# A first stage whose jobs are put in another order on four engines, with the PSUM pair of each job from a table

## The chip, the cores and the metric

The kernel runs on one core of one Trainium2 chip. The metric is the device time of one execution in microseconds, taken as the median of several runs. Lower is better.

## What is computed

There are 32 batches of 128 x 1024 values. The first half of the work is a linear cross-attention with a residual, the second a mixture of 64 experts of rank 16, again with a residual. Biases and shapes are cut here.

```python
def attention(x, context, Wq, Wkv, Wout, b_out, g):      # per batch: 128 channels x 1024 positions
    q = Wq @ x
    k, v = split(Wkv @ context)                          # 8 heads of 64 each
    q = softmax(q, over the 64 channels of a head) * 64 ** -0.5
    k = softmax(k, over the 1024 positions)
    ctx = einsum('hdn,hen->hde', k, v)
    out = Wout @ einsum('hde,hdn->hen', ctx, q) + b_out
    return (out - mean) * rsqrt(var + 1e-05) * g         # over the channels

def experts(x, A, B, Wr):                                # per row of 1024
    gates = softmax of the 16 largest of x @ Wr.T, zero elsewhere
    return 2.0 * einsum('nkr,kdr->nd', einsum('nd,krd->nkr', x, A) * gates, B)

x = x + attention(layernorm(x), ctx_4096, ...)
x = x + experts(layernorm(x), ...)
```

## The kernel before

All matrix products are made in split precision: each operand is held as a high and a low part in fp32r, and `split_products` (lines 50 to 54) makes three matmuls of it. The high part is written by ScalarE (a copy or an activation), the low part, the difference, by VectorE where the source is in PSUM and by GpSimd where it is in SBUF.

The first stage (lines 70 to 77 and each engine's `step`) is a software pipeline over the batches. In step s the queries (Q, four jobs) and the keys (K, four jobs) of batch s are projected and its context is turned (C); the exponentials of the keys of batch s - 1 are turned (KT, four jobs) and multiplied with the turned context (`add_weighted`, AW below, four jobs), the sum is folded with the weights (M), the normalised queries are turned (QT, four jobs) and multiplied with the folded matrix (`add_output`, AO, four jobs, the last of them one step later), and the input x of batch s + 1 is normalised (X). `DELAY` (line 74) holds by how many steps each kind lags. Steps 4 to 29 run in a loop of two steps a turn, the others (-1 to 3 and 30 to 33) are written out with `edge` set, where jobs that don't exist are left out. Step 32 is special on TensorE, VectorE and ScalarE (`last_step`): there the weights of the second stage are turned in between (`turn_a`, `weight_hi`, `weight_lo`), in the slots of the K, Q and C jobs named in `PLACES`.

PSUM has four pairs of banks. Pair 3 is the accumulator of AW and AO. The other three serve the 18 jobs of `RING` (line 70), whose order is also that of the jobs in TensorE's queue. The pair of a job is its place in `RING` modulo `SLOTS` = 3 (`slot`, line 227). Before it writes, TensorE waits in `wait_slot` (line 240) until the job that had the pair before it has been read: with three pairs in turn that is the job three places earlier in the ring. Which semaphore says so is in `slot_read` (line 224): for K jobs the exponential on ScalarE, for Q jobs the subtraction of the maximum on VectorE, for KT the copy on ScalarE, for C, M and QT the low part on VectorE.

The order on each engine is written out by hand in its `step`, and each engine works strictly in that order. The chains through a step are these:

- Q job: `max_queries`, `shift_queries` (VectorE), `exp_queries` (ScalarE), `sum_queries`, `invert_sums` (VectorE), `norm_queries` (GpSimd, line 513). All four must be done ahead of QT0.
- K job: `min_keys` (VectorE, line 906), `exp_keys` (ScalarE, line 642, an activation with an accumulator read). All four must be done ahead of the next step's KT0.
- KT job: `keys_copy`, `keys_hi` (ScalarE), `keys_lo` (GpSimd, line 517), then AW. `keys_hi` i waits until AW i - 2 is done, since its target has two buffers.
- AW3, `weighted_hi` (ScalarE), `weighted_lo` (VectorE), M, `folded_hi` (ScalarE), `folded_lo` (VectorE, line 937), then AO.
- QT job: `query_hi` (ScalarE, line 631), `query_lo` (VectorE, line 877), AO.
- x: `stats_x`, `mean_x` (VectorE, its last instruction writes the variance, line 921), `rstd_x` (GpSimd, line 492), `norm_x`, `x_hi` (ScalarE), `x_lo` (GpSimd), then the next step's Q0.
- AO3 of the step before last, `output` (ScalarE), then AW0, which overwrites the accumulator.

TensorE's order in a step before the change is KT0, Q0, KT1, AO3, K0, KT2, Q1, AW0, KT3, AW1, K1, Q2, QT0, AW2, AW3, K2, M0, QT1, Q3, QT2, AO0, K3, AO1, QT3, C0, AO2.

The second stage (`mix_step`, from about 1100 us on) isn't touched.

Of the kernel before, what the change touches and what calls it, by code (L numbers as in the profile page):

```python
# [72 lines left out]
SLOTS = 3  # L73
# [6 lines left out]
A_JOBS = 1 + KCH  # L80
# [10 lines left out]
def xattn_ffn(nc, x, context, Wq, Wkv, Wout, b_out, g, A, B, Wr, out):  # L91
# [4 lines left out]
    with ExitStack() as ctx:  # L96
# [130 lines left out]
        def slot(job):  # L227
            return ps[:, RING.index(job) % SLOTS]
# [4 lines left out]
        acc = ps[:, SLOTS]  # L233
# [90 lines left out]
        def weight_slot(n):  # L324

            pair = RING.index(PLACES[n]) % SLOTS if n < A_JOBS else (3, 0)[(n - A_JOBS) % 2]
            width = EXPERTS if n == 0 else P
            return ps[:, pair].rearrange("p a (b c) -> p (a b) c", c=P)[:, :, 0:width]
# [158 lines left out]
        def _(pool):  # L487
# [81 lines left out]
            def step(s, par, edge):  # L569
                X_, K, Q, C, KT, M, QT, O = (on(k, s, edge) for k in STAGES)  # L570
                if KT:
                    keys_lo(s - 1, 0)
                    keys_lo(s - 1, 1)
                    norm_queries(s - 1, 1 - par, 3)
# [4 lines left out]
                if edge and s == LAST:  # L579
                    invert_blocks(0)  # L580
# [4 lines left out]
                if X_ and edge and s == FIRST_STEP:  # L585
                    rstd_x(0)
                    x_lo(0, 0)
                    context_lo(0, 0)
                elif X_:
                    rstd_x(s + 1)  # L590
                    context_hi(s + 1, 1 - par)
                if Q:
                    norm_queries(s, par, 0)
                if edge and s == LAST:
                    scale_blocks(0)
                if X_ and not (edge and s == FIRST_STEP):
                    context_lo(s + 1, 1 - par)
                    x_lo(s + 1, 1 - par)
                if Q:
                    norm_queries(s, par, 1)  # L600
                    norm_queries(s, par, 2)
# [13 lines left out]
        def _(act):  # L615
# [46 lines left out]
            def folded_hi(b):  # L662
                act.wait_ge(m_made, b + 1)
                wait_for(act, o_part, 4 * b)
                for h in range(2):
                    r = slice(h * DH, (h + 1) * DH)
                    act.copy(m_hi[r, :, :], folded[r, :, h, :]).then_inc(m_hi_ready, 1)  # L667

            def norm_x(b, p):

                act.wait_ge(x_mean_ready, b + 1)
                act.activation(neg_mean[:, :], mv[:, 0:1], ACT.Copy, bias=0.0, scale=-1.0).then_inc(neg_mean_ready, 1)
                act.wait_ge(rstd_ready, b + 1)
                act.wait_ge(neg_mean_ready, b + 1)
                act.activation(shift[:, :], rstd[:, :], ACT.Copy, bias=0.0, scale=neg_mean[:, 0:1]).then_inc(shift_ready, 1)
                act.wait_ge(shift_ready, b + 1)
# [77 lines left out]
            def last_step(s, par):  # L754
# [20 lines left out]
                folded_hi(LAST)  # L775
# [10 lines left out]
            def step(s, par, edge):  # L786
# [12 lines left out]
                if O:  # L799
                    output(s - 2, par)  # L800
                if Q:
                    exp_queries(s, par, 0)
                if K:
                    exp_keys(s, par, 0)
                if KT:
                    keys_copy(s - 1, 2)
                    keys_hi(s - 1, 2)
                    keys_copy(s - 1, 3)
                    keys_hi(s - 1, 3)
                if edge and s == LAST:  # L810
                    square_rows(0)
                if K:
                    exp_keys(s, par, 1)
                if QT:
                    query_hi(s - 1, 1 - par, 0)
                if Q:
                    exp_queries(s, par, 1)
                if KT:
                    weighted_hi(s - 1)
                if K:  # L820
                    exp_keys(s, par, 2)
                if M:
                    folded_hi(s - 1)
                if QT:
                    query_hi(s - 1, 1 - par, 1)
                if Q:
# [3 lines left out]
                if X_:  # L830
                    norm_x(s + 1, 1 - par)
                    x_hi(s + 1, 1 - par)
                if QT:
# [5 lines left out]
                if Q:  # L839
# [663 lines left out]
```

## Time and profile before

| | us |
|---|---|
| median of 3 runs | 1877.52 (1876.82 to 1877.67) |
| profiled execution, its own time | 1879.68 |
| span of the profiled execution | 1878.0 |
| TensorE busy (share of the span) | 1810.4 (96%) |
| VectorE busy | 1482.9 (79%) |
| GpSimd busy | 1137.8 (61%) |
| ScalarE busy | 1036.7 (55%) |

The 1.7 us between the span and the execution's own time lie outside the recorded instructions. PE is TensorE's matmuls, PEld its weight loads, DVE VectorE, ACT ScalarE, POOL GpSimd. A busy engine isn't one at its peak: the ends of matmuls are modelled and overlap the next ones, so that only the distance from start to start tells how long a matmul holds the engine. The mean granted clock of TensorE over the span is 0.991 of full speed. The first stage takes about 1100 us of the span, the second the rest.

### The profile page before, as it was taken

The page shows a single profiled execution, that of the slowest core. Times are in us where ns is not written, and L with a number is a line of the kernel's source. Part 1 is how long each engine was busy: PE and PEld are TensorE (multiplying, and loading weights), DVE is VectorE, ACT ScalarE, POOL GpSimd, SP SyncE. Part 2 cuts the span into 40 slices and gives each one's busy share as a digit, 9 for nine tenths or more (in the row PEclk, how much of TensorE's full clock was granted, in tenths as well). Part 3 has the DMA queues.
Part 4 walks back from the last instruction along what each step waited for, and adds up shares of the span by engine and source line. Part 5 has one row for each costly group of instructions (what it writes and reads, how often), then busy time and mean ns, then how long its engine had stood idle before and what let it go on. Part 6 is the DMA issues. An engine that isn't in the chain of part 4 may idle for free.

```text
span 1878.0 us, 28175 instructions
## 1 busy us (share of the span) xinstructions
PE 1810.4 (96%) x9820; PEld 1558.6 (83%) x9820; DVE 1482.9 (79%) x1983; ACT 1036.7 (55%) x1267; POOL 1137.8 (61%) x552
## 2 busy tenths in 40 slices
PE   5999999999999999999999988999999999999998
PEld 3778888887887888788787777999999999999997
DVE  5988889888889888888888976777777777776751
ACT  3878787887878878787887852222222222222210
POOL 3767667676766767666676754555555555555541
PEclk9999999999999999999999998999999999999999
DMA  4112122121212112222222355444444444444431
GB/s 130 49 59 85 59 73 65 58 78 59 84 59 72 59 59 84 59 74 69 68 63 63 123 167 164 158 157 157 156 156 156 163 159 158 159 162 162 165 125 67
DMA packets 156651, 199.12 MB, mean 106 GB/s; under 512 B 75904, under 2 KB 118528, under 8 KB 156608
## 3 DMA queue, kind: packets, MB, share of 16 engines
q1 hardware_dynamic: 142960, 174.95, 28.5%
q0 software_dynamic: 4608, 16.78, 2.9%
q10 hardware_dynamic: 9040, 6.82, 1.3%
q8 instruction: 26, 0.43, 0.1%
q14 instruction: 17, 0.14, 0.0%
HBM read 131.40 MB, written 71.30 MB: 108 GB/s over the span
## 4 chain that ended last, share of the span: by engine, by line
PE 77%; DVE 9%; issue 8%; ACT 5%; DMA 1%; SPq 0%; ACTq 0%; POOL 0%; POOLq 0%; DVEq 0%
PE ps L52 23%; PE ps L54 22%; PE ps L53 22%; PE ps L1268 6%; PE ps L1258 3%; DVE k_min L906 2%; ACT ek L642 2%; DVE ql L877 2%; DVE m_lo L937 1%; DVE q_sum L897 1%; ACT m_hi L667 1%; ACT xn L678 1%; ACT qh L631 1%; DMA g<-in_L_xattn_g 0%; DMA work<-x_turn 0%
## 5 line engine op out<-in xcount | busy, mean ns | idle before, releaser
L513 POOL TENSOR_TENSOR eq<-eq,q_inv 128x1024 f32<-128x1024 f32 x128 | 242.7, 1906 | 133.9 <-DVE q_inv L902 133.9
L517 POOL TENSOR_TENSOR kT_lo<-kT,kT_hi 128x1024 fp32r<-128x1024 f32 x128 | 304.8, 2405 | 2.9 <-ACT kT_hi L624 2.8
L538 POOL TENSOR_TENSOR xT_lo<-work,xT_hi 128x1024 fp32r<-128x1024 f32 x32 | 76.5, 2390 | 302.3 <-ACT xT_hi L716 302.3
L52 PE MATMUL ps<-w_ra_hi,xT_hi 128*128 128x384 f32 (+1 forms) x768 | 251.3, 327 | 0.0
L53 PE MATMUL ps<-w_ra_lo,xT_hi 128*128 128x384 f32 (+1 forms) x768 | 250.9, 327 | 0.0
L54 PE MATMUL ps<-w_ra_hi,xT_lo 128*128 128x384 f32 (+1 forms) x768 | 250.7, 326 | 0.0
L642 ACT ACTIVATE ek<-ps,k_min 128x1024 f32<-128x1024 f32 x128 | 142.4, 1112 | 119.3 <-DVE k_min L906 119.2
L52 PE MATMUL ps<-w_b_hi,hT_hi 128*128 128x512 f32 x512 | 203.0, 396 | 3.6 <-POOL hT_lo L543 3.6
L54 PE MATMUL ps<-w_b_hi,hT_lo 128*128 128x512 f32 x512 | 201.0, 393 | 0.0
L53 PE MATMUL ps<-w_b_lo,hT_hi 128*128 128x512 f32 x512 | 200.5, 392 | 0.0
L906 DVE TENSOR_REDUCE k_min<-ps 128x1 f32<-128x1024 f32 x128 | 156.3, 1221 | 36.8 <-PE ps L54 35.2
L528 POOL TENSOR_TENSOR rstd_c<-var_c,minus_half 128x32 f32<-128x32 f32 x32 | 173.5, 5422 | 9.2 <-DVE var_c L972 9.2
L507 POOL TENSOR_TENSOR xn_lo<-xn,xn_hi 128x1024 fp32r<-128x1024 f32 x32 | 76.5, 2390 | 166.0 <-ACT xn_hi L684 166.0
L885 DVE TENSOR_REDUCE q_max<-ps 128x16 f32<-128x1024 f32 x128 | 156.0, 1219 | 19.4 <-PE ps L54 15.2
L631 ACT ACTIVATE qh<-ps,k_inv 128x1024 fp32r<-128x1024 f32 x128 | 142.6, 1114 | 48.5 <-PE ps L54 44.3
L877 DVE SCALAR_TENSOR_TENSOR ql<-ps,k_inv,qh 128x1024 fp32r<-128x1024 f32 x128 | 163.4, 1276 | 3.0 <-ACT qh L631 2.0
L891 DVE TENSOR_TENSOR eq<-ps,q_max 128x1024 f32<-128x1024 f32 x128 | 155.8, 1218 | 2.2
L897 DVE TENSOR_REDUCE q_sum<-eq 128x16 f32<-128x1024 f32 x128 | 154.7, 1209 | 1.0
L705 ACT ACTIVATE ps<-o_blk 128x1024 f32<-128x1024 f32 x29 | 29.8, 1029 | 213.1 <-DVE o_blk L962 213.1
L1268 PEld LDWEIGHTS ps<-ident,ek 128*128 128x128 f32 x1024 | 117.1, 141 | 35.1 <-ACT ek L642 18.2
L52 PEld LDWEIGHTS ps<-w_ra_hi,xT_hi 128*128 128x128 f32 x768 | 144.8, 189 | 1.2
L53 PEld LDWEIGHTS ps<-w_ra_lo,xT_hi 128*128 128x128 f32 x768 | 144.7, 188 | 1.2
(142 smaller groups left out, 4777.9 us busy)
## 6 DMA issues: line engine op xcount, KB each, us to landing
x_sb<-in_x SPq DMA_DIRECT2D x64, 512.0 KB, 4.4
ctx_hi<-in_ctx POOLq DMA_DIRECT2D x32, 512.0 KB, 3.6
ctx_sb<-in_ctx SPq DMA_DIRECT2D x32, 512.0 KB, 3.4
attention_out<-o_sb SPq DMA_DIRECT2D x32, 512.0 KB, 2.6
o_sb<-attention_out SPq DMA_DIRECT2D x32, 512.0 KB, 4.7
x_turn<-x_blk SPq DMA_DIRECT2D x32, 512.0 KB, 2.6
work<-x_turn SPq DMA_DIRECT2D x128, 128.0 KB, 2.8
h_turn<-h_blk SPq DMA_DIRECT2D x32, 512.0 KB, 3.4
```

Of the source, the lines that this page charges most:

```text
L52: pe.matmul(out, stat_hi, mov_hi, start=first, stop=False)
L53: pe.matmul(out, stat_hi, mov_lo, start=False, stop=False)
L54: return pe.matmul(out, stat_lo, mov_hi, start=False, stop=last)
L513: pool.tensor_tensor(v, v, per_row(q_inv[:, i, :], 2 * HEADS, DH), ALU.mult).then_inc(q_normed, 1)
L517: pool.tensor_tensor(kT_lo[:, i % 2, :, :], kT[:, i % 2, :, :], kT_hi[:, i % 2, :, :].bitcast(F32), ALU.subtract).then_inc(kT_lo_ready, 1)
L528: pool.tensor_tensor(rstd_c[:, :], var_c[:, :], w["minus_half"][:, 0:1].broadcast_to([P, NBLK]), ALU.pow).then_inc(rstd_c_ready, 1)
L631: act.activation(q_hi[:, j % 2, :], flat(f"QT{j}"), ACT.Copy, bias=0.0, scale=k_inv[:, p, j:j + 1]).then_inc(q_hi_ready, 1)
L642: act.activation(ek[p][:, i, :], flat(f"K{i}"), ACT.Exp, bias=k_min[:, p, i:i + 1], scale=-1.0, accum_out=k_sum[:, p, i:i + 1]).then_inc(k ...
L877: dve.scalar_tensor_tensor(out=q_lo[:, j % 2, :], in0=flat(f"QT{j}"), scalar=k_inv[:, p, j:j + 1], in1=q_hi[:, j % 2, :].bitcast(F32), op0 ...
L897: dve.tensor_reduce(q_sum[:, i, :], v, X, ALU.add).then_inc(q_summed, 1)
L906: dve.tensor_reduce(k_min[:, p, i:i + 1], flat(f"K{i}"), X, ALU.min).then_inc(k_min_ready, 1)
L1268: last = pe.transpose(out[:, n, j * P:(j + 1) * P], ek[1 - par][:, j, c:c + P], ident[:, :])
```

## The change

The pair of each job now stands in a table, `PAIR`, in place of the ring's modulo, and `wait_slot` looks backward for the last job with the same pair. `RING` itself is unchanged. In the table KT2 takes pair 2 (it was 1), Q1 pair 1 (2), KT3 pair 2 (0), K1 pair 0 (1), Q2 pair 1 (2) and QT0 pair 2 (0); the other twelve keep theirs. So seven jobs wait for another job than before: KT2 for KT1 (it was Q0), Q1 for Q0 (KT1), KT3 for KT2 (K0), K1 for K0 (KT2), K2 for Q2 (K1), M0 for QT0 (Q2), QT1 for K1 (QT0). The weights of the second stage follow their places to the new pairs.

TensorE: AW0 stands before Q1, AW1 before KT3, AO1 before K3. The new order is KT0, Q0, KT1, AO3, K0, KT2, AW0, Q1, AW1, KT3, K1, Q2, QT0, AW2, AW3, K2, M0, QT1, Q3, QT2, AO0, AO1, K3, QT3, C0, AO2.

ScalarE and VectorE: `norm_x` is cut in three functions and `folded_hi` and `folded_lo` take one half each; the instructions are the same. ScalarE's new order in a step: the copies and high parts of KT0 and KT1, output, those of KT2, expQ0, expK0, those of KT3, negated mean, expK1, shift, query_hi 0, weighted_hi, expQ1, expK2, folded_hi twice, query_hi 1, norm_x, expQ2, query_hi 2, x_hi, expQ3, query_hi 3, expK3, context_turned_hi. VectorE's: stats_x 0, invert_keys, maxQ0, stats_x 1, shiftQ0, minK0, sumQ3 of the batch before, mean_x, maxQ1, invert_sums 3, shiftQ1, sumQ0, minK1, maxQ2, shiftQ2, invert_sums 0, query_lo 0, weighted_lo, minK2, sumQ1, folded_lo twice, invert_sums 1, query_lo 1, maxQ3, shiftQ3, query_lo 2, minK3, sumQ2, query_lo 3, invert_sums 2, context_turned_lo. GpSimd's: keys_lo 0 and 1, rstd_x, keys_lo 2, norm_queries 3 of the batch before, keys_lo 3, the context's DMA, norm_queries 0, context_lo, norm_queries 1, x_lo, norm_queries 2.

The diff, cut to its core:

```diff
-SLOTS = 3
+PAIR = dict(zip(RING, (0, 1, 2, 0, 2, 1, 2, 0, 1, 2, 1, 2, 0, 1, 2, 0, 1, 2)))
...
         def slot(job):
-            return ps[:, RING.index(job) % SLOTS]
+            return ps[:, PAIR[job]]
...
             while True:
-                n -= SLOTS
+                n -= 1
                 if n < 0:
                     n, back = n + len(RING), back + 1
+                if PAIR[RING[n]] != PAIR[job]:
+                    continue
...
@@ GpSimd, step @@
+                    if KT:
+                        keys_lo(s - 1, 0)
+                        keys_lo(s - 1, 1)
+                    if X_:
+                        rstd_x(s + 1)
+                    if KT:
+                        keys_lo(s - 1, 2)
+                        norm_queries(s - 1, 1 - par, 3)
                     if edge and s == BATCHES:
                         invert_rows(0)
-                    keys_lo(s - 1, 2)
-                    keys_lo(s - 1, 3)
+                    if KT:
+                        keys_lo(s - 1, 3)
...
@@ ScalarE, step @@
+                if KT:
+                    keys_copy(s - 1, 2)
+                    keys_hi(s - 1, 2)
                 if Q:
                     exp_queries(s, par, 0)
                 if K:
                     exp_keys(s, par, 0)
...
                 if X_:
-                    norm_x(s + 1, 1 - par)
                     x_hi(s + 1, 1 - par)
+                if Q:
+                    exp_queries(s, par, 3)
                 if QT:
                     query_hi(s - 1, 1 - par, 3)
                 if K:
                     exp_keys(s, par, 3)
                 if C:
                     context_turned_hi(s)
-                if Q:
-                    exp_queries(s, par, 3)
...
@@ VectorE, step @@
                 if Q:
-                    invert_sums(s, 0)
+                    sum_queries(s, par, 1)
                 if M:
-                    folded_lo(s - 1)
-                if Q:
-                    sum_queries(s, par, 1)
+                    folded_lo(s - 1, 0)
+                    folded_lo(s - 1, 1)
+                if Q:
+                    invert_sums(s, 1)
                 if QT:
                     query_lo(s - 1, 1 - par, 1)
...
@@ TensorE, step @@
                 if KT:
                     turn_keys(s, par, 2, edge)
+                    add_weighted(s - 1, 0)
                 if Q:
                     queries(s, par, 1, edge)
                 if KT:
-                    add_weighted(s - 1, 0)
+                    add_weighted(s - 1, 1)
                     turn_keys(s, par, 3, edge)
-                    add_weighted(s - 1, 1)
...
                     add_output(s - 1, 0)
+                    add_output(s - 1, 1)
                 if K:
                     keys(s, par, 3, edge)
                 if QT:
-                    add_output(s - 1, 1)
                     turn_query(s, par, 3, edge)
```

## Rows read from the trace of the kernel before

**Rows 1.** Busy by window, one step: stretch, length, busy of each engine, clock, DMA

```profile
441.04:474.07 33.03, 32.41 (x181) 26.73 (x181) 29.23 (x34) 26.83 (x34) 22.97 (x13) 1.00 0.22 66
```

**Rows 2.** Timeline of TensorE in that step: start, duration, engine, line, operation

```profile
441.04 1.06 PE L1268 MATMUL ps<-ident,ek 128*128 128x128 f32 x8 [0.16 <-ACT ek L642]
...
449.23 0.39 PE L52 MATMUL ps<-kT_hi,cT_hi 128*128 128x512 f32 x1
...
450.60 1.03 PE L1268 MATMUL ps<-ident,ek 128*128 128x128 f32 x8
451.38 0.48 PE L52 MATMUL ps<-kT_hi,cT_hi 128*128 128x512 f32 x1
...
452.84 0.39 PE L52 MATMUL ps<-ctx_hi,wk_hi 128*128 128x512 f32 x1
...
460.34 0.39 PE L54 MATMUL ps<-ctx_hi,wk_lo 128*128 128x512 f32 x1
...
465.20 1.09 PE L1258 MATMUL ps<-ident,eq 128*128 128x128 f32 x8 [0.25 <-DVE m_lo L937]
466.04 0.48 PE L52 MATMUL ps<-qh,m_hi 128*128 128x512 f32 x1
...
467.76 0.50 PE L52 MATMUL ps<-ctx_hi,wk_hi 128*128 128x512 f32 x1
...
469.25 0.40 PE L52 MATMUL ps<-qh,m_hi 128*128 128x512 f32 x1
...
470.64 1.03 PE L1258 MATMUL ps<-ident,eq 128*128 128x128 f32 x8
471.51 1.04 PE L1276 MATMUL ps<-ident,ctx_sb 128*128 128x128 f32 x8
...
474.07 1.07 PE L1268 MATMUL ps<-ident,ek 128*128 128x128 f32 x8
```

**Rows 3.** The same timeline, VectorE

```profile
460.77 1.23 DVE L906 TENSOR_REDUCE k_min<-ps 128x1 f32<-128x1024 f32 x1
...
463.73 1.41 DVE L937 TENSOR_TENSOR m_lo<-ps,m_hi 64x512 fp32r<-64x512 f32 x2 [1.58 <-ACT m_hi L667]
465.17 1.22 DVE L897 TENSOR_REDUCE q_sum<-eq 128x16 f32<-128x1024 f32 x1
466.43 1.28 DVE L877 SCALAR_TENSOR_TENSOR ql<-ps,k_inv,qh 128x1024 fp32r<-128x1024 f32 x1
```

**Rows 4.** The same timeline, ScalarE

```profile
447.66 1.05 ACT L637 ACTIVATE eq<-eq 128x1024 f32<-128x1024 f32 x1
448.61 1.11 ACT L642 ACTIVATE ek<-ps,k_min 128x1024 f32<-128x1024 f32 x1
...
450.85 1.05 ACT L624 CAST kT_hi<-kT 128x1024 fp32r<-128x1024 f32 x1
...
471.71 1.12 ACT L631 ACTIVATE qh<-ps,k_inv 128x1024 fp32r<-128x1024 f32 x1
...
473.73 0.20 ACT L642 ACTIVATION_READ_ACCUMULATOR ek<-ps,k_min 128x1 f32 x1
```

**Rows 5.** The same timeline, GpSimd, in the step after it

```profile
478.70 4.77 POOL L517 TENSOR_TENSOR kT_lo<-kT,kT_hi 128x1024 fp32r<-128x1024 f32 x2
483.41 1.92 POOL L513 TENSOR_TENSOR eq<-eq,q_inv 128x1024 f32<-128x1024 f32 x1
...
490.68 0.57 POOL L492 TENSOR_TENSOR rstd<-veps,minus_half 128x1 f32<-128x1 f32 x1 [0.63 <-DVE veps L921]
```

**Rows 6.** Timeline of TensorE in steps 1 and 32

```profile
50.70 1.09 PE L1268 MATMUL ps<-ident,ek 128*128 128x128 f32 x8 [1.10 <-DVE eq L891]
...
1080.16 1.63 PE L1268 MATMUL ps<-ident,ek 128*128 128x128 f32 x8 [2.37 <-DVE w_ra_lo L948]
```

**Rows 7.** Timeline of VectorE and of GpSimd in step 32, side by side

```profile
1082.29 1.84 DVE L1054 SCALAR_TENSOR_TENSOR shift<-mv,rstd 128x1 f32<-128x1 f32 x1
...
1081.73 2.38 POOL L517 TENSOR_TENSOR kT_lo<-kT,kT_hi 128x1024 fp32r<-128x1024 f32 x1
```

More of the change, by code:

```diff
@@ L324, in weight_slot @@
         def weight_slot(n):
-            pair = RING.index(PLACES[n]) % SLOTS if n < A_JOBS else (3, 0)[(n - A_JOBS) % 2]
+            pair = PAIR[PLACES[n]] if n < A_JOBS else (3, 0)[(n - A_JOBS) % 2]
             width = EXPERTS if n == 0 else P
@@ L570, in step @@
                 X_, K, Q, C, KT, M, QT, O = (on(k, s, edge) for k in STAGES)
[L571 to L574, printed above, removed]
+                if edge and s == FIRST_STEP:
+                    rstd_x(0)
+                    x_lo(0, 0)
+                    context_lo(0, 0)
+                else:
+                    if KT:
[6 more added lines that the diff above has]
+                        norm_queries(s - 1, 1 - par, 3)
                     if edge and s == BATCHES:
                         invert_rows(0)
-                    keys_lo(s - 1, 2)
-                    keys_lo(s - 1, 3)
-                if edge and s == LAST:
-                    invert_blocks(0)
+                    if KT:
+                        keys_lo(s - 1, 3)
+                    if edge and s == LAST:
+                        invert_blocks(0)
+                    if X_:
+                        context_hi(s + 1, 1 - par)
+                    if Q:
+                        norm_queries(s, par, 0)
+                    if edge and s == LAST:
+                        scale_blocks(0)
+                    if X_:
+                        context_lo(s + 1, 1 - par)
+                    if Q:
+                        norm_queries(s, par, 1)
+                    if X_:
+                        x_lo(s + 1, 1 - par)
+                    if Q:
+                        norm_queries(s, par, 2)
                 if edge and s == BATCHES:
@@ L584, in step @@
                     rows_lo(0)
[L585 to L591, printed above, removed]
-                if Q:
[L593 to L598, printed above, removed]
-                if Q:
-                    norm_queries(s, par, 1)
-                    norm_queries(s, par, 2)
             context_hi(0, 0)
@@ L660, in weighted_hi, with folded_hi, negate_mean, shift_x @@
                 act.copy(t_hi[:, :], acc[:, 0]).then_inc(t_hi_ready, 1)
-            def folded_hi(b):
+            def folded_hi(b, h):
+                r = slice(h * DH, (h + 1) * DH)
                 act.wait_ge(m_made, b + 1)
                 wait_for(act, o_part, 4 * b)
[L665 to L669, printed above, removed]
+                act.copy(m_hi[r, :, :], folded[r, :, h, :]).then_inc(m_hi_ready, 1)
+            def negate_mean(b):
                 act.wait_ge(x_mean_ready, b + 1)
                 act.activation(neg_mean[:, :], mv[:, 0:1], ACT.Copy, bias=0.0, scale=-1.0).then_inc(neg_mean_ready, 1)
+            def shift_x(b):
                 act.wait_ge(rstd_ready, b + 1)
@@ L822, in step @@
                 if M:
-                    folded_hi(s - 1)
+                    folded_hi(s - 1, 0)
+                    folded_hi(s - 1, 1)
                 if QT:
                     query_hi(s - 1, 1 - par, 1)
+                if X_:
+                    norm_x(s + 1, 1 - par)
                 if Q:
@@ L931, in weighted_lo, with folded_lo @@
                 dve.tensor_tensor(t_lo[:, :], acc[:, 0], t_hi[:, :].bitcast(F32), ALU.subtract).then_inc(t_lo_ready, 1)
-            def folded_lo(b):
-                for h in range(2):
-                    r = slice(h * DH, (h + 1) * DH)
-                    dve.wait_ge(m_hi_ready, 2 * b + h + 1)
-                    dve.tensor_tensor(m_lo[r, :, :], folded[r, :, h, :], m_hi[r, :, :].bitcast(F32),
-                                      ALU.subtract).then_inc(m_lo_ready, 1)
+            def folded_lo(b, h):
+                r = slice(h * DH, (h + 1) * DH)
+                dve.wait_ge(m_hi_ready, 2 * b + h + 1)
+                dve.tensor_tensor(m_lo[r, :, :], folded[r, :, h, :], m_hi[r, :, :].bitcast(F32),
+                                  ALU.subtract).then_inc(m_lo_ready, 1)
             def context_turned_lo(b):
@@ L1136, in step @@
                                              op0=ALU.mult, op1=ALU.subtract).then_inc(z_lo_ready, 1)
+                if X_:
+                    stats_x(s + 1, 1 - par, 0)
+                if QT:
+                    invert_keys(s - 1, 1 - par)
                 if Q:
                     max_queries(s, 0)
+                if X_:
+                    stats_x(s + 1, 1 - par, 1)
+                if Q:
                     shift_queries(s, par, 0)
```

41 lines of the change are left out of this document (20 added, 21 removed).

## The prediction

> **What bounds the kernel now.** I read the busy table by window first. In one step of the first stage's loop TensorE is busy 32.41 us of 33.03 at a granted clock of 1.00, VectorE 29.23, ScalarE 26.83, GpSimd 22.97 [rows 1]. So TensorE sets the time, but busy hides small waits, because the end of a matmul is modelled. The second view is TensorE's timeline, read from start to start [rows 2]. One job of the ring is a block: six matmuls of 512 columns, or eight transposes. From the rows at 449.23, 450.60, 451.38 and 452.84: six matmuls behind matmuls take 1.37 us, eight transposes 0.78 (0.80 elsewhere), six matmuls behind transposes 1.46. Every block that takes longer holds a wait. Adding the 26 blocks of a step at these lengths gives about 31.4 us; the step is 33.03 (KT0 at 441.04 and at 474.07). About 1.6 us of a step are therefore waits, and nothing that reorders work can give more than that. The step occurs 30 times between KT0 of step 2 and KT0 of step 32, so the ceiling is 48 us.
>
> **Where the 1.6 us are.** (a) Between the end of K2 and QT2: K2's last matmul starts at 460.34, so K2 ends at 460.57 (0.23 later, as in a run of matmuls), and QT2 starts at 465.20: 4.63 us, for M0, QT1 and Q3 with some 3.8 us of work. The chain is minimum of K2 (DVE 460.77), exponential, m_hi, m_lo (DVE 463.73 to 465.14), QT2 [rows 2, 3]: about 0.85 us. (b) K3: QT2 and AO0 (add_output 0) end at 466.04 + 1.46 = 467.50, K3 starts at 467.76, 0.26 late, as it waits for q_lo 1 (DVE 466.43 to 467.71), which stands behind a q_sum (465.17). Starting cold, K3 then takes 469.25 - 467.76 = 1.49 and not 1.37. Together 0.38 [rows 2, 3]. (c) From QT3 (470.64) to KT0 (474.07) are 3.43 us for 0.80 + 0.80 + 1.46 = 3.06 us of work: 0.37, of which C0 is 0.07 late (471.51) and KT0 0.30, as it waits for the exponential of K3 with its accumulator read (ends 473.93) [rows 2, 4].
>
> **What the change does to them.** Every instruction stays; none is added or removed, and no duration changes. I laid the new queues out against each other, t = 0 at KT0's start, with the block lengths above and, for the other engines, start-to-start 1.13 to 1.25 on VectorE, 0.95 to 1.05 on ScalarE (eq at 447.66, ek at 448.61), and on GpSimd 2.36 for a keys_lo (two from 478.70 to 483.41), 1.86 for a norm_queries (483.41) and 0.6 for rstd (490.68) [rows 3 to 5]. A handover from TensorE takes 0.20 (460.57 to 460.77) to 0.25 (AW0's end 450.60 to kT_hi 450.85), one back 0.06 to 0.14 (465.14 to 465.20; 473.93 to 474.07) [rows 2 to 4].
>
> The chain (a) stays whole. AW3, K2, M0, QT1, Q3, QT2 follow each other as before; Q3 waits for K2's exponential and QT2 for m_lo as before; expQ1 goes before expK2, where ScalarE is idle; q_sum 1 now stands ahead of m_lo, where VectorE waited for m_hi anyway. Gain 0: it keeps its 4.63 us.
>
> The wait (b) goes. AO1 now stands between AO0 and K3, and q_lo 1 follows m_lo with only a 0.24 us reciprocal between. It ends 1.6 us behind m_lo; AO1 needs it 2.3 us behind (0.84 for QT2, 1.46 for AO0), K3 3.7. Gain 0.38 per step. The cover is 0.7 us.
>
> The wait (c) almost stays. QT3 ends 0.80 after its start; then 0.20 to 0.25 handover, 2.22 for query_hi 3, the exponential and its read (471.71 to 473.93), 0.14 back: 3.36 to 3.41 instead of 3.43, because x_hi no longer delays query_hi 3 [rows 4]. K3 now stands one block (1.37) closer to KT0, but its minimum (0.20 + 1.23 behind K3's end) is done before query_hi 3 is, so it costs nothing. Gain 0.02 to 0.07; I take 0.05.
>
> New waits, one by one, with their slack. AW0 comes before Q1 and needs output (s-2) copied: ScalarE does it 0.2 us earlier than needed, since expQ3 has left the head of the step. KT2, KT3, K2 and M0 now sit on the same pair as the job two before; their readers finish 1.6, 3.0, 0.9 and 1 us or more ahead. K1 is the tight one: its pair 0 was K0's, and expK0 now stands behind keys_hi 2, which waits for AW0, and expQ0. From AW0's end: 0.25 handover, 0.95 and 0.95 for keys_hi 2 and expQ0, 1.20 for the exponential of 1.10 and what its read of 0.20 adds, 0.14 back, 3.49; TensorE meanwhile does Q1, AW1, KT3: 1.37 + 1.37 + 0.78 = 3.52 [rows 2, 4]. Slack 0.03 (0.11 with the short handover): I take 0, and 0.25 as its upper bound (0.13 late and a cold start of 0.12 as K3's). Below nothing it can't go.
>
> GpSimd: rstd moves ahead of keys_lo 2 and normQ3, and the context's DMA issue ahead of normQ0. keys_lo 1 ends at 7.9, the variance comes at 9.0 (VectorE: minK0 6.1, q_sum 3 7.3, mean 8.6), rstd to 9.6, keys_lo 2 to 12.0, normQ3 to 13.8 (QT0 needs it at 14.6), keys_lo 3 14.05 to 16.4 (AW3 needs it at 16.8). The DMA issue, at 16.5, is behind all of them; its data is needed a quarter of a step later than it lands, and SP's queue is untouched. So all hidden, with 0.7 and 0.4 us of slack; uncovered they would cost what they lack, one for one.
>
> Sum for a step: 0.38 + 0.05 = 0.43 (0.15 with K1's bound, and 0.45 at best); 30 steps: 12.9 us (4.5 to 13.5).
>
> **The edges.** Step 0 has only K and Q jobs, and the new table puts all eight on pairs 0 and 1: Q1 waits for Q0, K2 for Q2. Laid out in the same way, Q3 starts 0.6 later. Step 1 gains it back: KT2 waited 1.10 us for Q0's subtraction (50.70) [rows 6] and now waits only for KT1's copy. Together -1 to +1; I take -0.5. Step 31 has two extra VectorE operations (block_rows, sum_squares), each about a q_sum (1.22) [rows 3], in front of Q2's subtraction, for which K2 now waits on its pair: it cost nothing there before; slack 0.9 against 2.4 less what VectorE idles, about +0.7 (0 to +1.5). Step 32: KT3 waited 2.37 us for a weight job's lower half (1080.16) and is now free of it [rows 6], but the same step's mean scaling then waits for a later rstd2, as invert_rows moved behind normQ3, so what is won is lost again: 0 (-2 to +1).
>
> In that last step shift_rows took 1.84 us on VectorE and ended when GpSimd's keys_lo did (1081.73 to 1084.11) [rows 7]: the two engines exclude each other there. If the new shift_rows starts just behind keys_lo 3's start, it waits to its end, 2.4 us, which is the +1 above. The Trainium skill, page "SBUF — State Buffer", section "Who interferes with whom", says that VectorE's second port pair is shared with GpSimd, locked for a whole instruction, and used by tensor_scalar in its fast modes and by operations with two SBUF inputs. By that rule the small variance operation of every step, a tensor_scalar too, could be blocked by keys_lo, which the change moves closer to it; the trace agrees for shift_rows, with its 1.84 us. That is the slow rival below.
>
> **Sum.** Profiled execution 1879.68: -12.9 - 0.5 + 0.7 + 0 = 1867.0. The median of the runs, 1877.52, lies 2.2 below the profiled one; so 1864.8.
>
> **The rivals.** First, K1: its wait comes out late by 0.1 to 0.13 and restarts cold. For it: slack 0.03 by one reading. Against: 0.11 by the other. 30 x 0.25 back: 1872.3. Second, the change moves nothing: expK3 is late on ScalarE, where expQ3 and x_hi now stand between query_hi 2 and query_hi 3 (slack 0.4), and what K3 gains KT0 loses. For it: (c) is what ends the step. Against: ScalarE is then 0.4 us early. Time 1877.7. Third, slower: keys_lo 1 still runs when VectorE reaches the variance operation at t = 8.8, and blocks it as shift_rows was blocked [rows 7]. Nothing on GpSimd can pass rstd, so with E the end of keys_lo 1, rstd ends at E + 0.7, keys_lo 2 at E + 3.1, normQ3 at E + 5.0, against QT0 at 14.6: it costs from E = 9.6 and makes the kernel slower from E = 10.0. I have E = 7.9. If one more keys_lo (2.36) stood before it, E = 10.25, 0.7 late less 0.43 won: +8 us, 1885.5. Before, this operation ran behind all four keys_lo.
>
> **How the numbers follow.** Forecast 0.68 (1861 to 1869), K1's wait 0.13, no change 0.11, slower 0.08. The range leaves out the last two: 1861 to 1873. A measurement of this kernel can tell about 0.2% (3.8 us) from no change; so faster 0.81, same 0.11, slower 0.08.
>
> **What would show it.** In the new trace the distance of two KT0 should be 32.60; K3 should follow AO1 without a gap and take 1.37; K2's end to QT2 should again be 4.63, QT3 to KT0 3.36 to 3.41. A gap ahead of K1 with ek as releaser means the first rival, one ahead of QT0 with GpSimd's eq as releaser, or a variance operation over 1 us long, the third. I am wrong if the period is above 32.8 or below 32.4: below would mean that chain (a) is shorter, which I hold fixed.

## The result, and the profile after

| | before | after |
|---|---|---|
| median of 10 runs each, us | 1877.74 (1876.82 to 1878.93) | 1871.59 (1868.91 to 1875.38) |
| profiled execution, its own time | 1879.68 | 1875.38 |
| span of the profiled execution | 1878.0 | 1873.7 |

The changed kernel takes 0.9969 of the time before (95% interval 0.996 to 0.9978): 6.15 us less, where 12.7 were forecast. The time lies inside the forecast range; the size of the gain is half of what was expected. The execution that was profiled is the slowest of the ten after, so its trace is compared with a second one below.

Busy by window, one step of the loop, from KT0 to KT0 (length; busy of PE, PEld, DVE, ACT, POOL; clock; DMA share; GB/s), answers to [rows 1]:

```profile
438.27:470.96 32.69, 32.19 (x180) 26.79 (x181) 29.19 (x34) 26.94 (x34) 22.98 (x12) 1.00 0.23 68
```

TensorE is busy 32.19 us instead of 32.41, the other engines as before, and the step is 0.34 shorter. TensorE's timeline of that step (start, duration, engine, line, operation, and in brackets a wait with its releaser) answers to [rows 2]:

```profile
438.27 1.06 PE L1288 MATMUL ps<-ident,ek 128*128 128x128 f32 x8
...
449.19 1.04 PE L1288 MATMUL ps<-ident,ek 128*128 128x128 f32 x8
449.98 0.47 PE L52 MATMUL ps<-ctx_hi,wk_hi 128*128 128x512 f32 x1
...
457.63 0.39 PE L54 MATMUL ps<-ctx_hi,wk_lo 128*128 128x512 f32 x1
...
462.48 1.09 PE L1278 MATMUL ps<-ident,eq 128*128 128x128 f32 x8 [0.25 <-DVE m_lo L954]
463.33 0.48 PE L52 MATMUL ps<-qh,m_hi 128*128 128x512 f32 x1
...
464.81 0.39 PE L52 MATMUL ps<-qh,m_hi 128*128 128x512 f32 x1
...
466.17 0.39 PE L52 MATMUL ps<-ctx_hi,wk_hi 128*128 128x512 f32 x1
...
467.54 1.04 PE L1278 MATMUL ps<-ident,eq 128*128 128x128 f32 x8
468.41 1.04 PE L1296 MATMUL ps<-ident,ctx_sb 128*128 128x128 f32 x8
...
470.96 1.06 PE L1288 MATMUL ps<-ident,ek 128*128 128x128 f32 x8
```

Chain (a): K2 ends at 457.63 + 0.23 = 457.86, QT2 starts at 462.48, 4.62 us as before. Wait (b) is gone: AO0 463.33, AO1 464.81, K3 466.17 and QT3 467.54 follow each other in 1.48, 1.36 and 1.37. K1 (449.98) is 0.79 behind KT3, without a wait. Chain (c) from QT3 (467.54) to KT0 (470.96) is still 3.42. ScalarE and VectorE at the same places, answering to [rows 4] and [rows 3]:

```profile
449.63 0.19 ACT L650 ACTIVATION_READ_ACCUMULATOR ek<-ps,k_min 128x1 f32 x1
...
468.61 1.12 ACT L639 ACTIVATE qh<-ps,k_inv 128x1024 fp32r<-128x1024 f32 x1 [0.54 <-PE ps L1278]
469.62 1.11 ACT L650 ACTIVATE ek<-ps,k_min 128x1024 f32<-128x1024 f32 x1
470.62 0.20 ACT L650 ACTIVATION_READ_ACCUMULATOR ek<-ps,k_min 128x1 f32 x1
```

```profile
447.10 0.15 DVE L939 TENSOR_SCALAR veps<-mv 128x1 f32<-128x1 f32 x1
...
461.02 1.41 DVE L954 TENSOR_TENSOR m_lo<-ps,m_hi 64x512 fp32r<-64x512 f32 x2 [0.61 <-ACT m_hi L674]
462.46 0.25 DVE L920 RECIPROCAL q_inv<-q_sum 128x16 f32<-128x16 f32 x1
462.77 1.28 DVE L895 SCALAR_TENSOR_TENSOR ql<-ps,k_inv,qh 128x1024 fp32r<-128x1024 f32 x1
```

GpSimd, answering to [rows 5]:

```profile
441.63 4.76 POOL L519 TENSOR_TENSOR kT_lo<-kT,kT_hi 128x1024 fp32r<-128x1024 f32 x2 [0.90 <-ACT kT_hi L632]
447.33 0.56 POOL L494 TENSOR_TENSOR rstd<-veps,minus_half 128x1 f32<-128x1 f32 x1 [0.95 <-DVE veps L939]
```

expK0's read, which K1's pair waits for, ends at 449.82, 0.16 ahead of K1. q_lo 1 follows m_lo, and no longer stands behind a q_sum. query_hi 3 now waits for QT3, 0.54 us: ScalarE was ready early. keys_lo 1 has ended (446.39) when the variance operation starts (447.10, 0.15 us long), so nothing blocks it.

**Where the time went.** I cut each trace at the first matmul of M0 in every step. The 29 intervals between M0 of step 1 and of step 30, the one into step 31, the one into step 32, what lies ahead of the first and what follows the last:

| us | start, to M0(1) | mean of 29 | into 31 | into 32 | rest |
|---|---|---|---|---|---|
| before | 64.66 | 33.017 | 33.72 | 37.15 | 784.98 |
| after | 66.21 | 32.661 | 34.42 | 37.81 | 788.09 |

Profiled against profiled the gain is 4.3: the loop gives 29 x 0.356 = 10.3, and the start takes back 1.55, step 31 0.70, step 32 0.66 and what follows 3.1. Cut into its parts, the step before has means of 4.33 (M0 to QT2), 5.43 (QT2 to QT3), 3.43 (QT3 to KT0) and 19.82 (KT0 to M0); after, 4.33, 5.05, 3.43 and 19.85. So QT2 to QT3, where (b) stood, is shorter by exactly 0.38, and QT3 to KT0, where (c) stands, by nothing. Each of these numbers is from one trace, and the stretches outside the loop differ between traces of the same code, as the last experiment shows.

The edges of the changed kernel, TensorE in step 0, step 31 and step 32; the row at 51.01 is KT2 of step 1 and answers to [rows 6]:

```profile
32.93 0.80 PE L52 MATMUL ps<-ctx_hi,wk_hi 128*128 128x512 f32 x1 [3.01 <-DVE eq L909]
...
38.41 0.80 PE L52 MATMUL ps<-wq_hi,xn_hi 128*128 128x512 f32 x1 [2.55 <-ACT ek L650]
...
51.01 1.09 PE L1288 MATMUL ps<-ident,ek 128*128 128x128 f32 x8
...
1043.08 0.38 PE L1362 MATMUL ps<-sq_part,row_mean 128*128 128x32 f32 x2 [1.32 <-DVE sq_part L983]
...
1069.13 1.09 PE L1288 MATMUL ps<-ident,ek 128*128 128x128 f32 x8
...
1075.40 1.06 PE L1278 MATMUL ps<-ident,eq 128*128 128x128 f32 x8 [1.32 <-POOL eq L515]
...
1083.99 1.97 PE L1342 MATMUL ps<-ident,hg 128*128 128x128 f32 x8 [2.83 <-DVE w_ra_lo L965]
```

In step 0, K2 (32.93) waits 3.01 us for Q2's subtraction on its new pair. In step 31 it is the row-mean matmul of `average(0)` that waits, 1.32 us, for a sum of squares; before, it waited 0.29 there. VectorE gets to the sum of squares later because it waits for Q1, which now stands one block later on TensorE. In step 32 KT3's wait of [rows 6] is gone (1069.13), but three others stand behind it. VectorE and GpSimd there, answering to [rows 7]:

```profile
1075.79 2.34 DVE L1071 SCALAR_TENSOR_TENSOR shift<-mv,rstd 128x1 f32<-128x1 f32 x1 [2.88 <-POOL rstd L525]
1078.05 1.21 DVE L983 TENSOR_REDUCE sq_part<-sq_sb 128x32 f32<-128x1024 f32 x1
1079.18 1.21 DVE L965 TENSOR_TENSOR w_ra_lo<-ps,w_ra_hi 128x1024 fp32r<-128x1024 f32 x1
```

```profile
1075.22 0.53 POOL L525 TENSOR_TENSOR rstd<-veps,minus_half 128x1 f32<-128x1 f32 x1
1075.73 2.38 POOL L519 TENSOR_TENSOR kT_lo<-kT,kT_hi 128x1024 fp32r<-128x1024 f32 x1
```

The reciprocal root comes only at 1075.75; the shift of one value a row starts 0.06 us behind the keys' lower half on GpSimd and lasts as long as it, 2.34 us. A sum of squares and the weight jobs' lower halves queue behind it.

### The profile page after: what moved, and what is told of

Read it like the earlier page. It is cut to its first block, busy times and chain, and to the rows that moved or that the text cites. A ratio compares the mean times of both kernels' runs of the same rounds, so it can differ in the third digit from the quotient of the medians.

```text
span 1873.7 us, 28205 instructions
## 1 busy us (share of the span) xinstructions
PE 1805.8 (96%) x9820; PEld 1562.5 (83%) x9820; DVE 1484.2 (79%) x1983; ACT 1042.1 (56%) x1267; POOL 1140.4 (61%) x552
## 4 chain that ended last, share of the span: by engine, by line
PE 82%; DVE 6%; issue 6%; ACT 4%; DMA 1%; POOL 1%; SPq 0%; POOLq 0%; ACTq 0%; DVEq 0%
PE ps L52 24%; PE ps L54 23%; PE ps L53 23%; PE ps L1288 6%; PE ps L1278 5%; DVE k_min L924 2%; ACT ek L650 2%; DVE m_lo L954 1%; ACT m_hi L674 1%; ACT qh L639 1%; DMA out_sb<-b_turned 0%; DMA g<-in_L_xattn_g 0%; PE ps L1342 0%; POOL kT_lo L519 0%; DVE q_max L903 0%
## 5 line engine op out<-in xcount | busy, mean ns | idle before, releaser
L627 ACT COPY kT<-ps 128x1024 f32<-128x1024 f32 x128 | 130.1, 1016 | 45.9 <-PE ps L1288 42.9
L54 PEld LDWEIGHTS ps<-w_ra_hi,xT_lo 128*128 128x128 f32 x768 | 145.0, 189 | 0.0
```

Source lines behind the costliest of these rows:

```text
L54: return pe.matmul(out, stat_lo, mov_hi, start=False, stop=last)
```

## The experiments

**The loop: which row of work ended a step.** Each part alone, and then the two that matter together.

> The kernel before with one edit: VectorE sums the queries of job 1 ahead of folded_lo instead of behind it. Theory A: the whole gain of the loop comes from q_lo 1 following m_lo at once, so that K3 no longer waits; the period between two M0 falls from 33.02 to 32.65, nothing changes in steps 0, 31 and 32, so 31 x 0.37 = 11.5 us are won: 1866.2 us (1865 to 1868), more than the change itself. Theory B: the block AO1 between AO0 and K3 is what covers the wait; then the period stays at 33.0 and the time at 1877.7.

```diff
                     invert_sums(s, 0)
-                if M:
-                    folded_lo(s - 1)
                 if Q:
                     sum_queries(s, par, 1)
+                if M:
+                    folded_lo(s - 1)
```

1876.67 us, ratio 0.9993 (0.9984 to 1.0002), mean interval 32.96. The theory of one wait worth 0.38 fell. K3's wait did go (QT2 to QT3 takes 5.05), but QT3 to KT0 grew from 3.43 to 3.77 in the mean (3.73 and 3.81 in turn). ScalarE's timeline shows what took its place:

```profile
466.02 1.12 ACT L631 ACTIVATE qh<-ps,k_inv 128x1024 fp32r<-128x1024 f32 x1 [1.38 <-PE ps L54]
467.03 0.19 ACT L672 ACTIVATE neg_mean<-mv 128x1 f32<-128x1 f32 x1
467.31 0.29 ACT L675 ACTIVATE shift<-rstd,neg_mean 128x1 f32<-128x1 f32 x1
467.64 1.24 ACT L678 ACTIVATE xn<-x_sb,shift,rstd 128x1024 f32<-128x1024 f32 x1
468.92 1.05 ACT L684 CAST xn_hi<-xn 128x1024 fp32r<-128x1024 f32 x1
469.87 1.11 ACT L631 ACTIVATE qh<-ps,k_inv 128x1024 fp32r<-128x1024 f32 x1
470.88 1.10 ACT L642 ACTIVATE ek<-ps,k_min 128x1024 f32<-128x1024 f32 x1
471.88 0.20 ACT L642 ACTIVATION_READ_ACCUMULATOR ek<-ps,k_min 128x1 f32 x1
```

An unbroken row from the end of AO0 (released at 466.02) over query_hi 2, the normalising of x and query_hi 3 to the read that KT0 waits for (472.21). It was there before as well, from 467.78 to 473.93 without a gap, and hidden behind K3's wait: two rows of work end a step within hundredths of each other. The expectation that nothing changes outside the loop missed too: the interval into step 31 is 34.52, where the kernel before has 33.72 (more on this at the third experiment).

> The kernel before with the ScalarE edit alone (norm_x ahead of expQ2), the fourth corner beside the kernel before (33.02), the VectorE edit alone (32.97) and both (32.63). Theory C (two rows of work end a step in parallel, and only both edits together shorten it): alone it takes off only what query_hi 3 waited for x_hi, 0.07 us: period 32.95 (32.92 to 33.02). Rival: the two gains add, then this edit alone is worth 0.34 less 0.05 and the period is 32.7.

```diff
                     query_hi(s - 1, 1 - par, 1)
+                if X_:
+                    norm_x(s + 1, 1 - par)
                 if Q:
...
                 if X_:
-                    norm_x(s + 1, 1 - par)
                     x_hi(s + 1, 1 - par)
```

1880.03 us in one run; mean interval 33.015, against 33.017 before. The row on ScalarE is now short, and K3's wait stays (QT2 to QT3 5.43, QT3 to KT0 3.43). I had expected a few hundredths (32.95), and the measured 0.002 is next to nothing.

> The kernel before with two edits: the sum of the queries of job 1 ahead of folded_lo on VectorE (as in the first experiment), and on ScalarE norm_x ahead of expQ2, with x_hi left behind query_hi 2. Theory C: in the first experiment K3's wait went and KT0's grew by as much, because on ScalarE query_hi 2 (released by AO0), the three instructions of norm_x, x_hi, query_hi 3 and expK3 stand in one unbroken row that ends 6.45 us behind AO0's end at KT0; with norm_x out of that row the period falls to 32.66, and with the old pairs and orders the ends of the stage cost what they did: 1877.7 - 31 x 0.36 = 1866.5 us (1865 to 1868.5). Rival: something else holds KT0, and the period stays at 32.97.

Both edits above, on the kernel before. 1867.52 us, ratio 0.9938 (0.9925 to 0.9952), mean interval 32.63 (QT2 to QT3 5.05, QT3 to KT0 3.43). ScalarE now waits 1.24 for QT3 instead of running in one unbroken row:

```profile
465.94 1.12 ACT L631 ACTIVATE qh<-ps,k_inv 128x1024 fp32r<-128x1024 f32 x1 [1.24 <-PE ps L1259]
466.96 1.11 ACT L642 ACTIVATE ek<-ps,k_min 128x1024 f32<-128x1024 f32 x1
```

| mean interval, us | ScalarE as before | norm_x earlier |
|---|---|---|
| VectorE as before | 33.017 | 33.015 |
| q_sum 1 ahead of m_lo | 32.963 | 32.626 |

Alone, 0.054 and 0.002; together, 0.391. Neither edit has a price of its own. The whole gain of the loop, and slightly more, is in two moved calls; the table, TensorE's order and GpSimd's aren't needed for it, and this kernel is faster than the changed one (11.5 us below the kernel before measured beside it).

The interval into step 31 is 34.30 here, so this kernel loses there what the changed one does (34.42), with the old pairs and TensorE's old order. A VectorE operation at the start of step 31 shows why; first this kernel's VectorE and GpSimd, then VectorE in the changed kernel:

```profile
1025.35 1.91 DVE L956 TENSOR_SCALAR row_mean<-ident_sum 128x128 f32<-128x128 f32 x1
```

```profile
1025.27 1.90 POOL L513 TENSOR_TENSOR eq<-eq,q_inv 128x1024 f32<-128x1024 f32 x1
```

```profile
1028.54 0.23 DVE L972 TENSOR_SCALAR row_mean<-ident_sum 128x128 f32<-128x128 f32 x1
```

It starts 0.08 behind a GpSimd operation and lasts as long as it, 1.91 us where it takes 0.23 in the changed kernel (1.82 in the first experiment; 0.48 before, where it started near the end of such an operation). VectorE is then late, and KT2 waits for Q0's subtraction on its old pair, 0.68 here and 0.60 in the first experiment. That the two follow from each other I read from the order of the rows; no run moves this operation alone.

> The kernel before with one edit: TensorE does AO1 ahead of K3. Theory A: q_lo 1 is still late, so AO1 waits for it where K3 did; period 33.0 (32.95 to 33.1). Theory B: period 32.66.

AO1 put right behind AO0, in the kernel before. 1878.23 us in one run, mean interval 33.021. The wait for q_lo 1 moves from K3 to AO1, which starts at 467.21 where AO0 (465.49) had ended at 466.95. TensorE's order gains nothing.

> The changed kernel with K3 back between AO0 and AO1 on TensorE. Theory A: q_lo 1 is early enough for K3 there too, period 32.66 as in the changed kernel. Theory B: K3 waits again, period 33.0.

The changed kernel with K3 again between AO0 and AO1. 1872.33 us in one run, mean interval 32.660, QT2 to QT3 5.05: the same as the changed kernel. So the 0.38 comes from q_lo 1's place on VectorE, not from AO1's on TensorE, though the forecast's prose gave both as its cause.

> The kernel before with the new table of pairs and all orders as before. Theory A (the table is what costs at the start): M0 of step 1 comes at 66.2 or later instead of 64.66, since Q1 waits for Q0 and K2 for Q2 in step 0; in the loop KT3 waits some 0.1 us for KT2's copy, period 33.0 to 33.2. Rival: the new orders cost at the start; then M0 of step 1 stays at 64.7.

The kernel before with only the table. 1883.56 us in one run, mean interval 33.226: 0.21 slower. QT2 to KT0 is unchanged within 0.01, KT0 to M0 takes 20.03 instead of 19.82; the block ahead of KT3 takes 1.54 instead of 1.37, where KT3 waits for KT2's copy. The table isn't free with the old orders. M0 of step 1 comes at 65.36: neither the 66.2 of the theory nor the 64.7 of the rival.

> The changed kernel with the old pairs in all steps. Theory: the new orders need the table: KT3, on K0's pair, waits for expK0, which now stands behind AW0, keys_hi 2 and expQ0 and ends some 3.5 us behind AW0's end, while KT3 is due 2.7 behind it; period 32.66 + 0.7 to 0.9 = 33.4 to 33.6, slower than before. Rival: the table is only needed at other places and the period stays at 32.66. M0 of step 1 at 65.2 or earlier in both.

```diff
-PAIR = dict(zip(RING, (0, 1, 2, 0, 2, 1, 2, 0, 1, 2, 1, 2, 0, 1, 2, 0, 1, 2)))
+PAIR = dict(zip(RING, (0, 1, 2) * 6))
```

In the changed kernel. 1889.8 us in one run, mean interval 33.366: 0.70 slower than the changed kernel, all between KT0 and M0 (20.56). KT3 then shares a pair with K0, and expK0 stands late in ScalarE's new order; KT3's row, then ScalarE's read that it waits for:

```profile
456.01 0.66 PE L1288 MATMUL ps<-ident,ek 128*128 128x128 f32 x4 [0.52 <-ACT ek L650]
```

```profile
455.77 0.19 ACT L650 ACTIVATION_READ_ACCUMULATOR ek<-ps,k_min 128x1 f32 x1
```

So the new ScalarE and TensorE orders need the table. No run shows a gain in the loop that comes from the table itself.

**The edges: what is lost outside the loop.**

> The changed kernel with the old pairs in steps 0 and 32 alone. Theory (the pairs are what costs at the start): M0 of step 1 at 62.7 to 63.5 as with all three places undone, instead of 66.21; the interval into step 31 stays at 34.42; that into step 32 falls from 37.81 to 35 to 37, since A5 no longer waits for the lower half of A4, the rest coming from GpSimd's order.

The changed kernel with the old pairs in steps 0 and 32. 1867.81 us in one run. The start is 62.28 instead of 66.21. The interval into step 32 is 36.89, where after has 37.81 and its repeated trace 37.06: with the other orders as they are, the pairs matter little there. KT3's wait for the weight job is back on the old pairs, 1.53 us, without making the interval longer.

> The changed kernel with GpSimd's old order in step 32 alone (norm_queries 3 and invert_rows ahead of keys_lo 2). Theory: the VectorE operation that scales the mean no longer waits for rstd2 (2.88 us) and for keys_lo (2.34 us long); the interval into step 32 falls from 37.81 by 1.5 to 3. Rival: it is all in the pairs, and the interval stays at 37.8. M0 of step 1 stays at 66.2.

```diff
                     if edge and s == BATCHES:
+                        norm_queries(s - 1, 1 - par, 3)
                         invert_rows(0)
-                    if KT:
+                        keys_lo(s - 1, 2)
                         keys_lo(s - 1, 3)
```

The changed kernel with GpSimd's old order in step 32, the new one (the other branch) elsewhere. 1867.8 us in one run. The interval into step 32 is 34.26 instead of 37.81. A5, which waited 2.83 us, now waits 1.82, and QT0 (1072.67) doesn't wait:

```profile
1072.67 1.04 PE L1280 MATMUL ps<-ident,eq 128*128 128x128 f32 x8
...
1079.98 1.09 PE L1344 MATMUL ps<-ident,hg 128*128 128x128 f32 x8 [1.82 <-DVE w_ra_lo L967]
```

The gain doesn't come from the blocked shift, as the expectation had it in part: the shift still stands beside a keys_lo and takes 2.33 us. It comes with norm_queries 3 and the reciprocal root ahead of keys_lo 2: QT0's wait of 1.32 and the shift's of 2.88 are gone. M0 of step 1 comes at 64.88, not at the 66.2 that I had expected to stay.

```profile
1071.79 2.33 DVE L1073 SCALAR_TENSOR_TENSOR shift<-mv,rstd 128x1 f32<-128x1 f32 x1
```

These intervals can be compared only at the same granted clock, and it differs:

| into step 32, us | mean clock there 1.00 | 0.97 | 0.95 |
|---|---|---|---|
| kernel before and its small edits | 35.56 (e11) | | 37.15 (before), 36.25 (e1), 36.57 (e2), 35.76 (e7) |
| only the table new | 34.97 (e3) | | |
| GpSimd's new order | 37.06 (e12), 37.07 (e4), 36.94 (e10), 36.89 (e8, e5) | 37.81 (after) | |
| GpSimd's old order, the rest new | 34.26 (e9), 34.06 (e6) | | |

At a clock of 1.00 GpSimd's order loses 2.7 to 2.8 us in step 32, and the change as a whole 1.4 to 1.5 in this interval, although its first part belongs to the faster loop. The kernel before has one such trace.

> The changed kernel with average(0) in step 31 behind AW2 instead of ahead of it on TensorE. Theory: TensorE stands 1.0 us at average(0) for VectorE's sum of squares, which came later as VectorE waits for the later Q1; behind AW2 (1.46 us) it is covered, but K2 then waits for Q2's subtraction on its pair: the interval into step 31 falls from 34.42 to 33.9 to 34.1. Rival (my forecast's reason): only K2's wait for Q2's subtraction counts, and it stays at 34.4.

`average(0)` one job later, behind AW2. 1869.48 us in one run; the interval into step 31 is 34.04 instead of 34.42. What is then left of the loss is the wait that the forecast named, K2 for Q2's subtraction:

```profile
1043.10 0.50 PE L52 MATMUL ps<-ctx_hi,wk_hi 128*128 128x512 f32 x1 [0.46 <-DVE eq L909]
```

> The changed kernel with three edges undone: steps 0 and 32 use the old pairs (place in the ring modulo 3), in step 32 GpSimd does norm_queries 3 and invert_rows ahead of keys_lo 2 as before, and in step 31 TensorE does average(0) behind AW2 instead of ahead of it. The loop is that of the changed kernel. Theory A (the rest of the gain is lost in these three places): period 32.66; M0 of step 1 at 64.7 to 65.2 instead of 66.21; the interval into step 31 33.4 to 33.7 instead of 34.42; that into step 32 37.2 instead of 37.81; together about 3 us less than the changed kernel, 1868.5 us (1867 to 1870). Rival (the loss lies in the clock and the transition to the second stage): these intervals don't shrink, or what they give is lost behind step 32, and the time stays near 1871.6.

The changed kernel with the three edits of the edges together. 1864.58 us (1863.23 to 1867.42), ratio 0.9933 (0.9919 to 0.9946), faster than both kernels by median. Start 62.71, mean interval 32.638, then 34.01 and 34.06. The start and the interval into step 32 gave more than expected (64.7 and 37.2), the one into step 31 less (33.7). The 34.06 comes with the old pairs in step 32, 34.26 with the new ones (e9), and 34.97 with the table as the only change (e3), against 35.56 for the kernel with the old ones at the same clock (e11): the table or the other engines' orders shorten that interval by 0.6 to 1.5 us. This is the best version found, 13.4 us below the kernel before measured beside it; of that the loop gives 29 x 0.38 = 11.0.

> The changed kernel as it is, once more, to see what of its profile repeats. Theory: the loop (32.66) and the interval into step 31 (34.42) repeat to 0.03 us; M0 of step 1 lies between 63.9 and 66.4, where four kernels with the same first steps had it, and what follows M0 of step 32 takes 784 to 786 us as in the other kernels, not 788.1 again; those two vary with the stretches at half clock. Rival: the 788.1 us belong to the change and repeat. The median stays at 1871.6 (1869 to 1875) either way.

The changed kernel once more: 1870.94 us (1870.08 to 1872.33), ratio 0.9964 (0.9951 to 0.9978). Start 64.95, mean 32.652, then 34.41 and 37.06, rest 785.87. The loop and step 31 repeat to 0.01; the 788.09 of the rest doesn't, nor the start.

The start by the mean granted clock between 25 and 45 us, in which all the stretches at the lower level ahead of M0(1) lie (TensorE's clock has two levels, and the lower one, 1.2 GHz, is half of full speed):

| M0(1) at, us | clock 0.91 | 0.83 | 0.74 | 0.66 |
|---|---|---|---|---|
| old pairs, VectorE's and ScalarE's orders old or with one or two calls moved | 63.58 (e1) | 64.66 (before), 64.08 (e2) | 63.97 (e7) | 65.96 (e11) |
| new pairs and orders | 63.92 (e10) | 64.88 (e9) | 66.21 (after), 64.95 (e12), 66.40 (e4) | |
| new orders, old pairs in step 0 | 62.71 (e6), 62.28 (e8) | | | |
| new orders, old pairs in every step | | | 64.54 (e5) | |
| new pairs, old orders | | 65.36 (e3) | | |

The means are 64.45 for the first line and 65.3 for the second, but most of the scatter goes with the clock. These are the windows of e10, e6 and the changed kernel:

```profile
25.00:45.00 20.00, 13.54 (x58) 9.91 (x56) 15.35 (x18) 11.15 (x17) 10.40 (x7) 0.91 0.15 47
```

```profile
25.00:45.00 20.00, 13.20 (x58) 9.66 (x57) 16.59 (x20) 12.63 (x19) 11.46 (x7) 0.91 0.28 83
```

```profile
25.00:45.00 20.00, 13.53 (x48) 9.62 (x47) 13.88 (x17) 8.98 (x14) 9.62 (x6) 0.74 0.08 26
```

At the same clock, 0.91, I count from the first matmul of Q0 in step 0 to M0(1): 45.94 with new pairs (e10), 44.42 and 44.45 with old ones (e6, e8), and 45.81 with everything old there (e1). So the new pairs in step 0 cost 1.5 us by their waits, which is what the new orders had won, and the whole change costs 0.1. The kernels with new pairs lie 2.8 above e6 and e8 in the mean (65.3 against 62.5); what exceeds the 1.5 goes with the clock and with when Q0 starts. The changed kernel's wait of 3.01 us for K2 is there in all five traces of the second line (2.97 to 3.01), at 0.91 as at 0.74, so the wait alone doesn't set how long the clock stays low; what does stays open.

## Why the prediction was half right

- **Chain (a) keeps 4.63:** right, 4.62.
- **Wait (b), 0.38 a step:** the size is right to the hundredth (5.43 to 5.05), but a step of the reasoning failed. The forecast priced (b) and (c) as separate terms that add. They are two rows of work in parallel: (b) alone is worth 0.05 (e1), ScalarE's edit alone nothing (e11), both 0.39 (e7). The forecast's second rival described this effect ("what K3 gains KT0 loses"), though it named expQ3 and x_hi on ScalarE as the cause; it didn't come about because `norm_x` had left the row. The half of the cause that was TensorE's order is wrong (e2, e4).
- **Chain (c), from 3.43 to between 3.36 and 3.41:** wrong; it stayed at 3.43. "x_hi no longer delays query_hi 3" and "C0 is 0.07 late" were one misreading: eight transposes that follow on without a wait take 0.79 when matmuls come next and 0.87 when transposes do, in every kernel here. QT3 takes 0.87 before and after, so C0 was never late, and query_hi 3 already started 0.20 behind its end [rows 2, 4]. 0.05 a step too much, 1.5 us in all; another 0.02 to 0.03 a step are lost between KT0 and M0, spread over blocks of matmuls that take 1.36 to 1.40, for which no cause was found.
- **Loop together:** 0.356 a step measured, 0.43 forecast; over 29 intervals 10.3 instead of 12.5, so 2.1 of the missing us. The period shown above is 32.69, the sign asked for was 32.60.
- **K1, and GpSimd in the loop:** right. K1 starts 0.16 behind the read; of that the forecast counts 0.14 as handover, which leaves 0.02 of slack where 0.03 to 0.11 was forecast, so K1 came out on time by very little. The variance operation isn't blocked (keys_lo 1 ends at t = 8.1, forecast 7.9). The first and the third rival are out. The third would not have come about with a late keys_lo either: the same operation in step 32, on one value per row, takes 0.15 in the middle of a keys_lo in the kernel before, and in all the other traces:

```profile
1078.82 0.15 DVE L1050 TENSOR_SCALAR veps<-mv 128x1 f32<-128x1 f32 x1
```

```profile
1076.97 2.42 POOL L517 TENSOR_TENSOR kT_lo<-kT,kT_hi 128x1024 fp32r<-128x1024 f32 x1 [0.89 <-ACT kT_hi L624]
```

- **Start, -0.5 forecast (-1 to +1):** a gain was forecast and none is shown. K2 waits 3.01 us for Q2's subtraction, and Q3 starts at 38.41 where it started at 36.40, 2.0 later. That much is the profiled run with its slow clock: where the granted clock is 1.00 up to Q3, it starts at 37.02 (e10) against 36.00 (e1), 0.8 later counted from Q0, near the forecast's 0.6. Measured +1.55 in the profiled run, +0.8 as a mean of five traces against five, +0.1 at the same clock of 0.91. Step 1 did lose KT2's wait of 1.10 [rows 6], as forecast, but it only makes up for step 0.
- **Step 31, +0.7 forecast:** the interval grew by 0.70 where the loop's shrank by 0.36, so the step costs 1.06. The wait is at `average(0)`, 1.32 us, not at K2's pair; with `average(0)` moved (0.38, e10), K2's wait of the forecast appears behind it, 0.46. The mechanism named was second in line, behind another wait.
- **Step 32, 0 forecast (-2 to +1):** +0.66, and -0.09 in the repeated trace, but at the same clock of 1.00 the interval grows by 1.4 to 1.5 (from 35.56), and with the loop's 0.36 the step costs some 1.8. The mechanism is right and its sizes aren't: with GpSimd's old order the interval is 34.26 (e9), so that only 1.3 is won against 35.56, the loop's 0.36 with it, though KT3's wait of 2.37 is gone; norm_queries 3 and the reciprocal root behind keys_lo 2 cost 2.7 to 2.8. That the win hangs on the table is not so, since the old pairs there come out the same (e6, e8). That shift_rows waits out keys_lo held, but it does so in e9 too and isn't what makes the difference. The Trainium skill, page "SBUF — State Buffer", section "Who interferes with whom", says that the port pair shared by VectorE and GpSimd is an exclusive lock; the trace agrees, with 2.34 us beside a keys_lo of 2.38.
- **After the first stage, 0 forecast:** +3.1 in the profiled run, +0.9 in the repeated one. The second stage's code is the same. The seven other traces with the new orders have 784.2 to 785.9 here, those of the kernel before and its small edits 783.1 to 785.6, so most of the 3.1 is scatter; the mean granted clock there is 0.98 in the profiled run and 0.99 in the repeated one. A few tenths that belong to the change can't be excluded, and their cause is open.

By the medians: 12.7 forecast, 6.15 measured. Of the difference of 6.5, 2.1 are the loop, 0.4 step 31 (0.70 for 0.27 with its share of the loop's gain) and some 1.3 the start; the other 2.7 lie in and behind step 32. At a clock of 1.00 step 32 accounts for some 1.9 of them (+1.5 where the forecast has the loop's -0.43); what is left is within the scatter of single traces. So two steps of the forecast failed. It added (b) and (c) as terms that each hold alone, with a 0.05 for (c) that isn't there, which makes 2.1 us; and it put the edges at +0.2 together, where they and what follows took back about 4 of the 10.3 that the loop gave; the terms of the start (-0.5) and of step 32 (0) were mis-sized, and step 31's named another wait than the one that came. That the time still fell inside the range is due to the range's slow end, which was there for K1's wait, and that wait didn't come.

## What to carry to other kernels

Before a wait is priced, look for the rows of work beside it that end within a few tenths of it: a wait's length is what all of them together can give, and each edit alone may show nothing, so test them as a table of two by two. Written-out edge steps deserve a layout of their own when a loop's order is copied to them; here the changed kernel lost at and behind the edges about 4 of the 10 us that it won in the loop, and undoing the change in three places gave 7 us. A block's length depends on the block that follows it, so compare like with like before calling a start late. And single traces of the same code differ by the granted clock, so compare a stretch outside the loop only with one at the same clock.

## What the runs showed of the hardware that was unexpected

Eight transposes that follow on without a wait hold TensorE for 0.79 us when matmuls come next and for 0.87 when transposes do. What a GpSimd operation on 1024 values per row does to a small VectorE operation beside it depends on the operation: one with two inputs on one value per row (SCALAR_TENSOR_TENSOR) took 2.34 us, to the end of a keys_lo; a TENSOR_SCALAR on 128 values per row took 1.91 and 1.82, to the end of a norm_queries, against 0.23 in the changed kernel; a TENSOR_SCALAR on one value per row took 0.15 in the middle of a keys_lo, no longer than elsewhere. The time to the first M0 differed by up to 2.5 us between executions of kernels that are the same there (63.92 to 66.40), along with the granted clock ahead of it (0.91 and 0.74 between 25 and 45 us).
